# Dense gathers and per-share work in the attention stage of a graph network kernel

## The edit

Gathers follow the sorted edges in 403 dense groups of 512, whatever tile the edges belong to, into a buffer of eight group places. SyncE brings each group's index from memory, waits until a place is free, and counts the groups that have arrived. The work on a group is done for each tile that it holds edges of: 451 shares, in the old ring of six. Three tables made in the first stage tell for each share which group must have arrived, at which place it lies, and for each group how many shares must be done before its place is free; SyncE, VectorE and TensorE read them into registers in their loops. Several rings of semaphores become single counters, and raw, logit and prob move into memory of an older tile. In the first hunk on tables below, lines that compute parts of them are left out.

```diff
@@ -58,6 +58,7 @@
...
 S_DST = 259
+DEEP = 8
 EPS = 1e-5
...
@@ -92,6 +93,9 @@
...
     TURNS_M, TURNS = turns_of(SIZE_M), turns_of(SIZE)
+    DENSE = -(-E // SIZE)
+    SHARES = DENSE + NT - 1
+    assert (TURNS - 1) * RING < SHARES <= TURNS * RING and DENSE > 2 * DEEP and DENSE <= P * -(-TURNS * RING // P)
     GROUPS_M, GROUPS = TURNS_M * RING, TURNS * RING
...
@@ -707,12 +714,68 @@
...
 
-                end_buckets(1, SIZE)
-                find_owners(group_f[1], GC, owner_i[2])
-                find_starts(1, SIZE, group_f[1], GC)
-                v.up(dve.tensor_scalar(first[:, :], all_owner[:, 0:GC], float(NT - 1), float(P), ALU.min, ALU.mult))
-                v.up(dve.tensor_scalar(start_i[:, :], all_start[:, 0:GC], float(E), None, ALU.min))
-                v.up(dve.tensor_scalar(at_a[:, :], all_start[:, 0:GC], float(E), None, ALU.min))
+                place_now, needed_i, freed_i = (groups_i[:, k * GC:(k + 1) * GC] for k in range(3))
+                def share_groups():
+                    held = tcount[0]
+                    shift = SIZE.bit_length() - 1
+                    begun, ended = cum, spare
+                    v.up(dve.tensor_tensor_scan(tend[:, :], tcount[1][:, :], nil[:, 0:1].to_broadcast([P, NT]), 0.0, ALU.add, ALU.add))
+                    v.up(dve.tensor_tensor(groups[:, :], tend[:, :], tcount[1][:, :], ALU.subtract))
...
+                    v.up(dve.scalar_tensor_tensor(groups[:, :], ended[:, 0:NT], 1.0, held[:, :], ALU.add, ALU.mult))
+                    v.up(dve.tensor_tensor_scan(tend[:, :], groups[:, :], nil[:, 0:1].to_broadcast([P, NT]), 0.0, ALU.add, ALU.add))
+                    v.up(dve.tensor_tensor(held[:, :], begun[:, 1:NT + 1], begun[:, 0:NT], ALU.subtract))
+                    v.up(dve.tensor_tensor(held[:, :], held[:, :], groups[:, :], ALU.subtract))
+                    find_owners(group_f[1], GC, owner_i[2])
+                    past, past2, start = all_past[:, 0:GC, :], all_past2[:, 0:GC, :], all_start[:, 0:GC]
...
+                    v.up(dve.tensor_scalar(place_now[:, :], place_now[:, :], DEEP - 1, None, ALU.bitwise_and))
+                    v.up(dve.tensor_reduce(start, past2, AX.X, ALU.add))
+                    v.up(dve.tensor_scalar(place_now[:, :], place_now[:, :], float(ROW), None, ALU.mult))
+                    v.up(dve.tensor_scalar(freed_i[:, :], start, float(RING), None, ALU.add))
+                share_groups()
                 v.up(dve.tensor_copy(keep_i[:, :], keep_f[:, :]))
...
@@ -846,7 +909,8 @@
...
                 for table, columns, here in ((owner_b, GC_M, owner_i[0]), (owner_m, GC_M, owner_i[1]), (owner_a, GC, owner_i[2]),
-                                             (start_a, GC, start_i), (first_a, GC, first)):
+                                             (start_a, GC, start_i), (first_a, GC, first), (place_a, GC, groups_i[:, 0:GC]),
+                                             (needed_a, GC, groups_i[:, GC:2 * GC]), (freed_a, GC, groups_i[:, 2 * GC:3 * GC])):
                     act.dma_start(table.ap().rearrange("(p c) -> p c", c=columns), here[:, :]).then_inc(owner_stored, 16)
...
@@ -1757,10 +1821,14 @@
...
                 spread_e = s4("spread_e", [P, RING, GROUP, P])
-                gathered = s4("gathered_z", [P, RING, GROUP, ROW])
-                raw = s4("raw", [P, 2, SIZE])
-                logit = s4("logit", [P, 2, SIZE])
-                prob = s4("prob", [P, 2, GROUP, P])
+                gathered = s4("gathered_z", [P, GROUP, DEEP, ROW])
+                idx_a = s4("idx_a", [P, DEEP, GROUP, 4], U32)
+                place_sb = s4("place_sb", [1, P * GC], I32)
+                needed_sb = s4("needed_sb", [1, P * GC], I32)
+                freed_slots = slots_sb_b[:, :, :].rearrange("p g w -> p (g w)")
+                raw, logit = (freed_slots[:, k * 2 * SIZE:(k + 1) * 2 * SIZE].rearrange("p (b e) -> p b e", b=2) for k in range(2))
+                freed_sb = freed_slots[0:1, 6 * SIZE:6 * SIZE + P * GC].bitcast(I32)
+                prob = freed_slots[:, 4 * SIZE:6 * SIZE].rearrange("p (b u e) -> p b u e", b=2, u=GROUP)
                 probT = s4("probT", [P, 2, SIZE])
...
@@ -1776,15 +1844,23 @@
...
                 raw_made = sem("raw_made")
-                logit_made = ring_of_sems("logit_made")
+                logit_made = sem("logit_made")
                 top_made = sem("top_made")
...
                 dropped = sem("dropped")
-                maxed = ring_of_sems("maxed")
+                maxed = sem("maxed")
                 prob_made = sem("prob_made")
                 prob_turned = sem("prob_turned")
-                probT_made = ring_of_sems("probT_made")
+                probT_made = sem("probT_made")
+                tables_landed = sem("tables_landed")
+                arrived = sem("arrived")
+                shares_done = sem("shares_done")
+                listed = staged + [sem("listed6"), sem("listed7")]
+                fetched = landed + [sem("fetched6"), sem("fetched7")]
+                LISTED = [TURNS_BEFORE[2]] * RING + [0] * (DEEP - RING)
+                FETCHED = [LANDED_BEFORE[2]] * RING + [0] * (DEEP - RING)
                 turn0 = TURNS_BEFORE[2]
+                in_rows = gathered[:, :, :, :].rearrange("p u n w -> p u (n w)")
                 block = four.enter_context(nc.Block())
...
@@ -1804,35 +1880,77 @@
...
                     begin()
-                    for q in range(max(lag for _, lag in stages)):
+                    for i in range((TURNS - 1) * RING, SHARES + max(lag for _, lag in stages)):
                         for stage, lag in stages:
-                            if q < lag:
-                                stage(TURNS - 1, q - lag + RING)
+                            if i - lag < SHARES:
+                                stage((i - lag) // RING, (i - lag) % RING)
+
+                def value_at(eng, table, turn, q, low, high):
+                    return eng.value_load(table[0:1, bass.ds(turn * RING + q, 1)], min_val=low, max_val=high)
+
+                @block.sync
+                def _(sp):
+                    for table, here in ((freed_a, freed_sb), (needed_a, needed_sb), (place_a, place_sb)):
+                        sp.dma_start(here[:, :], table.ap().rearrange("(a t) -> a t", a=1)).then_inc(tables_landed, 16)
+
+                    def list_group(turn, q):
+
+                        if not isinstance(turn, int) or turn:
+                            freed = sp.value_load(freed_sb[0:1, bass.ds(turn * DEEP + q, 1)], min_val=RING, max_val=RING + SHARES)
+                            sp.wait_ge(shares_done, freed)
+                        sp.dma_start(idx_a[:, q, :, :].bitcast(F32),
+                                     sorted_f.ap()[bass.ds(turn * (DEEP * SIZE) + q * SIZE, SIZE), :].rearrange("(p u) w -> p u w", u=GROUP))\
+                            .then_inc(listed[q], 16)
+
+                    def arrive(turn, q):
+                        sp.wait_ge(fetched[q], turn * (16 * GROUP) + (FETCHED[q] + 16 * GROUP))
+                        sp.sem_inc(arrived, 1)
+
+                    LAG = 2
+                    for q in range(DEEP):
+                        list_group(0, q)
+                        if q == 0:
+                            sp.wait_ge(tables_landed, 48)
+                        if q >= LAG:
+                            arrive(0, q - LAG)
+                    with sp.Fori(1, DENSE // DEEP) as turn:
+                        for q in range(DEEP):
+                            list_group(turn, q)
+                            if q >= LAG:
+                                arrive(turn, q - LAG)
+                            else:
+                                arrive(turn - 1, q - LAG + DEEP)
+                    for n in range(DENSE // DEEP * DEEP, DENSE + LAG):
+                        if n < DENSE:
+                            list_group(n // DEEP, n % DEEP)
+                        arrive((n - LAG) // DEEP, (n - LAG) % DEEP)
 
...
                 def _(pool):
-                    with pool.Fori(0, TURNS) as turn:
-                        for q in range(RING):
-
-                            pool.wait_ge(staged[q], turn + (turn0 + 1))
-                            pool.nop(nofuse=True)
-                            for u in range(GROUP):
-                                pool.indirect_dma_start(
-                                    gathered[:, q, u, 0:DENOM + 1], None, z_table.ap(),
-                                    bass.IndirectOffsetOnAxis(ap=index[:, q, u:u + 1], axis=0)).then_inc(landed[q], 16)
-                    for q in range(RING):
-                        pool.wait_ge(landed[q], LANDED_BEFORE[2] + TURNS * GROUP * 16)
+                    def gather(turn, q):
+                        pool.wait_ge(listed[q], turn * 16 + (LISTED[q] + 16))
+                        pool.nop(nofuse=True)
+                        for u in range(GROUP):
+                            pool.indirect_dma_start(
```

(123 more changed lines are left out.)

## The program it belongs to

```python
z = h @ W.T
logits = z[src] @ a_src + z[dst] @ a_dst + e_feat @ a_e
e = leaky_relu(logits, 0.2)
m = segment_max(e, dst)
ex = exp(e - m[dst])
denom = segment_sum(ex, dst)
h_out = segment_sum((ex / denom[dst])[:, None] * z[src], dst)
```

## The kernel as it stood

| | before |
|---|---|
| median of 3 runs | 7672.73 us (7667.25 to 7673.19) |
| the profiled execution's own time | 7655.27 us |
| its span | 7653.5 us |
| first and last start of the attention gathers | 5298.5 and 7582.4 us |
| TensorE / VectorE / ScalarE / GpSimd busy, 6500 to 6600 us | 67% / 68% / 68% / 76% |
| granted TensorE clock, 6500 to 6600 us | 0.95 |

### Profiler output for the unedited kernel

One profiled execution on the slowest core, in us unless ns is written; L12 is line 12 of the kernel. 1 busy time (PEld: TensorE's weight loads), 2 busy tenths in 40 slices (PEclk: granted clock), 3 DMA queues, 4 the chain that ended last, 5 costly groups with the idle time before them and its releaser, 6 DMA issues. The chain is left out here.

```text
span 7653.5 us, 106718 instructions
## 1 busy us (share of the span) xinstructions
PE 5373.7 (70%) x19514; PEld 3464.7 (45%) x19514; DVE 4414.1 (58%) x12206; ACT 2447.1 (32%) x7784; POOL 5089.6 (67%) x5387
## 2 busy tenths in 40 slices
PE   7999777777777777665656566776666666666664
PEld 3443444444444444443434344444555555555553
DVE  8871777777433333554555544336666666666667
ACT  2333111111111111000000000005666666666666
POOL 0000777777777776777777777774777777777774
PEclk9999999999999998777777777668999999999998
DMA  4445444444444445555555553332333333333333
GB/s 158 153 168 189 138 147 147 146 147 146 149 149 157 152 152 162 152 147 150 145 149 148 148 138 113 111 111 83 106 105 106 106 106 106 106 106 105 106 106 101
DMA packets 431691, 1017.25 MB, mean 133 GB/s; under 512 B 161112, under 2 KB 227032, under 8 KB 406405
## 3 DMA queue, kind: packets, MB, share of 16 engines
q0 software_dynamic: 255552, 698.40, 32.7%
q1 hardware_dynamic: 119266, 187.63, 7.3%
q10 hardware_dynamic: 56800, 130.45, 4.8%
HBM read 791.00 MB, written 225.08 MB: 133 GB/s over the span
## 5 line engine op out<-in xcount | busy, mean ns | idle before, releaser
L1025 POOL DMA_INDIRECT gathered_f<-table_f,index x1716 | 1640.1, 956 | 705.6 <-issue 485.3
L1820 POOL DMA_INDIRECT gathered_z<-z_table,index x1824 | 1729.6, 948 | 563.8 <-issue 459.4
L1422 POOL DMA_INDIRECT gathered_b<-table_b,index x1716 | 1629.5, 950 | 551.5 <-issue 475.0
L1565 PE MATMUL ps_sum_b<-gathered_b,match_b 128*128 128x257 f32 x3432 | 1310.1, 530 | 804.8 <-DMA gathered_b<-table_b,index 568.3
L1565 PEld LDWEIGHTS ps_sum_b<-gathered_b,match_b 128*128 128x128 f32 x3432 | 819.2, 258 | 1282.3 <-issue 653.8
L1208 PE MATMUL ps_sum_f<-gathered_f,match_f 128*128 128x257 f32 x3432 | 975.9, 414 | 564.7 <-DMA gathered_f<-table_f,index 510.5
L1959 PE MATMUL ps_o<-gathered_z,probT 128*128 128x258 f32 x3648 | 1026.8, 430 | 389.3 <-ACT probT L1861 389.3
L1208 PEld LDWEIGHTS ps_sum_f<-gathered_f,match_f 128*128 128x128 f32 x3432 | 639.5, 199 | 952.0 <-DMA gathered_f<-table_f,index 521.2
L1475 DVE TENSOR_TENSOR acc_b<-acc_b,ps_sum_b 128x257 f32 x858 | 362.9, 423 | 1123.3 <-PE ps_sum_b L1565 1100.5
L1959 PEld LDWEIGHTS ps_o<-gathered_z,probT 128*128 128x128 f32 x3648 | 723.9, 208 | 591.8 <-issue 334.9
L1086 DVE TENSOR_TENSOR acc_f<-acc_f,ps_sum_f 128x257 f32 x858 | 362.7, 423 | 975.7 <-PE ps_sum_f L1208 955.5
(11 more groups left out here) (270 smaller groups left out, 5948.1 us busy)
## 6 DMA issues: line engine op xcount, KB each, us to landing
table_f<-acc_b ACTq DMA_DIRECT2D x98, 1024.0 KB, 4.2
table_b<-acc_b SPq DMA_DIRECT2D x98, 1024.0 KB, 4.6
feat_b<-in_edge_attr_dram SPq DMA_DIRECT2D x66, 781.2 KB
gathered_z<-z_table,index POOLq DMA_INDIRECT x1824
gathered_f<-table_f,index POOLq DMA_INDIRECT x1716
gathered_b<-table_b,index POOLq DMA_INDIRECT x1716
slots_sb_a<-sorted_f SPq DMA_DIRECT2D x456, 8.0 KB
z_table<-z_row SPq DMA_DIRECT2D x49, 129.0 KB, 2.1
```

The source lines that it names most:

```text
L1025: pool.indirect_dma_start(gathered[:, q, u, 0:D], None, rows_of_f, bass.IndirectOffsetOnAxis(ap=index[:, q, u:u + 1], axis=0)).then_inc(la ...
L1422: pool.indirect_dma_start(gathered[:, q, u, 0:D], None, rows_of_b, bass.IndirectOffsetOnAxis(ap=index[:, q, u:u + 1], axis=0)).then_inc(la ...
L1565: last = nc.tensor.matmul(ps_sum[:, q % SUM_BANKS, 0:COUNT + 1], match[:, q, u, :], gathered[:, q, u, 0:COUNT + 1], start=(u == 0), stop=( ...
L1820: pool.indirect_dma_start(gathered[:, q, u, 0:DENOM + 1], None, z_table.ap(), bass.IndirectOffsetOnAxis(ap=index[:, q, u:u + 1], axis=0)). ...
```

## On the chip

The edit cost 10.4% of the run time.

The changed kernel takes 8469.71 us (median of 4 runs, 8468.46 to 8472.06) against 7671.89 us of the kernel before beside it: ratio 1.1041, 95% interval 1.1022 to 1.1061. It is 798 us slower, where 198 us were forecast.

A forecast was written before the change was run, and what follows sets the result against it. TensorE and ScalarE's ring, 5.3 to 5.7 us a share, with VectorE about 5.4, was taken as the bound: 5.5 us x 451 = 2480 instead of 2284, 196 us more, plus some 10 for tables; 7870 us, range 7620 to 8000.

The forecast's parts named there:

- GpSimd's gathers set the pace: GpSimd in the attention stage: four gathers per group and nothing else, 5.0 us a group, 2284 us for 456 groups.
- 53 of 456 groups fewer: Gathers on GpSimd: 403 x 5.01 = 2019 us, a gain only if a share takes under 4.5 us on every other engine.
- a ring: TensorE and ScalarE, per share: sum to score transposes, raw, small reads, copy, next sum; about 4.1 us, 5.3 to 5.7 with reads.
- TensorE's two reads: TensorE, between the wait for ACT's copy and the sum: two table entries read into registers, uncovered, 1.2 to 1.6 us.
- The step that failed: TensorE's part per share, from the sum's start to the end of the next scores' transposes: 2.4 us.
- gets two entries as well: VectorE per share: 4.6 us plus two table reads, partly behind its masks, about 5.4 us.
- The term of 10 us for the longer tables: Start of the kernel: the longer tables add some 10 us.
- strongest way to the other side: Reads overlap each other and the waits: share 4.7 us, stage 2120, kernel 7520; faster by over 0.2% given 0.24.

## Afterwards

### Why the prediction was wrong: the reads were sized, the clock that they cost was not

The change took 798 us where the prediction had 198 us, slower in both. The main cause of the measured outcome is two reads of a table into TensorE's registers in every round, placed after the wait for ScalarE's copy of the probabilities, together with the fall of TensorE's clock that their pause brings. Two such reads, added alone to the kernel before with nothing else of the change, take it from 7658.6 to 8487.8 us (one run).

1. That GpSimd's gathers set the pace before, and that 53 of 456 groups fewer would save about 265 us if the other engines kept up, was right. Before, 1824 gathers stood 5.0 us apart per group with 0.30 us between them and next to nothing awaited. In a version of the changed kernel with TensorE's reads at the head of its round and VectorE's behind one operation over the scores each, the gathers take 2047 us instead of 2284, and the kernel 7438.7 us, ratio 0.9715 (0.9699 to 0.9731) to the kernel before. In the kernel as changed none of this arrives, as GpSimd waits 1122 us for free places and their indices.

2. TensorE and ScalarE wait for each other in a ring: the sum, the transposes of the next scores, ScalarE's operation on them (raw), its copy of the probabilities, the next sum. That TensorE's two reads would be exposed in it, at 1.2 to 1.6 us, and make it 5.3 to 5.7 us, was right for rounds at full clock: 5.66 us from a sum of 2.00 us to the next, with 1.61 us between the copy's end and the sum where it was 0.15. Keeping TensorE busy in the pause with 12 transposes that nobody reads, the register reads still exposed, gave 5.84 us as the mean round, 8012.3 us in all.

3. The step that failed is the sum's duration in that ring, "sum (start 6504.01) to the end of the transposes of the next scores (6506.42), 2.4 us". It was read from a round at full clock and kept for the slowed ring. There TensorE stands idle 2.6 us in the mean before each sum (1179.5 us over 451). The granted clock is 0.57 over a sum that takes 3.42 us and 1.00 over one that takes 2.00 us (the levels are 1.2 and 2.4 GHz), and the sum's matmuls go from 430 to 544 ns in the mean. Of the 176 sums between 6000 and 7200 us 111 took over 2.6 us, before 48 of 239. From such a slow sum to the next it is 7.50 us in the mean, from a fast one 5.69: with TensorE and ScalarE waiting for each other, the lost time is not caught up. The mean round became 6.82 us, not 5.5. The clock's part is what the 12 transposes gave back, 457 us of 798; the other 340 us are the exposed reads, net of five rounds fewer, the later start and a longer end. So of the 600 us that the forecast lacked, 457 are the clock's, and most of the rest is that the mean round at full clock was 5.84 us instead of 5.5 (an estimate: 0.34 x 451 = 153 us).

   "TensorE: Matmul & The Clock Gate" of the Trainium skill, in its section "HAM oscillation" (HAM is its name for the clock gate), describes a loop whose waits let the clock fall in every round, so that each burst starts slow. The trace agrees in part: 0.57 over such a burst, here after reads into registers and not after a wait for a DMA, but 65 of the 176 sums still ran fast.

4. That VectorE, which "gets two entries as well", needs "about 5.4" us a round was near in size and without effect on the measured kernel. VectorE stands 1.0 us for its reads before v_edge, its first operation on the gathered rows, but moving only them left the kernel at 8462.6 us, the idle time going to its wait for the sum. With TensorE's reads moved to the head of its round, VectorE's became the limit: 5.69 us a round, 7946.5 us, ratio 1.0378 (1.0361 to 1.0395).

5. The term of 10 us for the longer tables was right in size: the attention gathers start at 5316.4 us instead of 5298.5, and in five other versions with the same tables at 5305.2 to 5315.7, so 7 to 18 us later. Some 5 us of this are there at the first gather of the kernel (776.6 against 771.1 us). No run isolated the rest. The end, from the last gather on, is 33 us longer, for which the prediction had no term. Its own terms add up to 7879 us, which it gives as 7870.

The prediction's strongest way to the other side, reads that hide behind the waits, at 7520 us, did not occur in the kernel as changed. It took moving the reads on both engines, and then the kernel took 7438.7 us.

### What to carry to other kernels

A read from memory into a register cost 0.6 to 0.8 us of an engine's order of instructions here, also where the engine itself stood idle. Place it right behind dispatched work that is at least as long, ahead of the wait and not behind it, with one read per such piece of work. Before sizing a slowed loop, ask what the pauses do to TensorE's clock: a term read from rounds at full clock took up to 1.7 times as long in the timeline shown here (3.42 against 2.00 us). A test that adds the suspected cost alone to the kernel before can settle such a question in one run.

### What the runs showed of the hardware

- A load of one table entry takes 0.30 us in the sequencer's record. With the arithmetic around it the next one starts 0.8 us later on TensorE and 0.6 us later on VectorE. Two in a row do not overlap: on TensorE they put 1.61 us between the copy and the sum where it was 0.15.
- Such a read runs while work already handed to the engine goes on: behind 0.75 us and 0.69 us of VectorE work, one each, 0.22 us of idle time is left, where two reads together behind the 0.69 us left 0.94. "Advanced Engine Details and Errata" of the Trainium skill says, under "Sequencer Loop", that engine instructions are pushed into a queue and that the sequencer executes control instructions itself. The overlap measured here fits that.
- Pauses of 2.6 us in the mean before each sum, with TensorE busy 61% of the window, came with a mean granted clock of 0.78. With 12 further transposes per round that nobody reads it was busy 75% at a clock of 1.00, and the kernel was 457 us faster for doing more work.
- TensorE was busy 69% of the window, with the same work per round, both in the fastest version and in the one with VectorE's two reads behind a single operation, at clocks of 1.00 and 0.94. Its mean pause before a sum, 5800 to 7400 us, was 1.18 us in the first (404.0 us over 342) and 0.82 us in the second (261.0 over 318). Neither figure by itself tells the clock; what does was not tested.
